# Two waits in the load queue, ahead of the later weights' transfers

## The diff under test

Ahead of the issue of the second keys' weights the queue now waits until the first values' weights have landed and until both transfers of the third token group have landed. Everything behind these waits in the queue is issued later; its order is the same.

```diff
@@ -338,6 +338,8 @@
             sp.dma_start(w01[:, DH:2 * DH], mem_w1).then_inc(w1_in, 16)
             window_in(2, PRE, T)
             sp.dma_start(xw[0:YB - S, T, :], window[S:YB, :]).then_inc(x_in[2], 16)
+            sp.wait_ge(v_in[0], 16)
+            sp.wait_ge(x_in[2], 32)
             sp.dma_start(keys_raw[1], in_rows[:, :, GW:2 * GW]).then_inc(k_last_in, 16)
             values_in(1)
             sp.dma_start(gam[:, :], mh_gamma).then_inc(gam_in, 16)
```

## The program it belongs to

```python
ss = rmsnorm(seq, store_norm_g)
keys, values = split(ss @ w_kv)                    # 8 heads of 128, chunks of 64 tokens
# per chunk and head: gradient of sum(mean((silu(k @ w0) @ w1 - v)**2) * lr) in w0 and w1
grads = vmap(grad(chunk_loss))((mem_w0, mem_w1), keys, lr, values)
momentum = scan(mom_gate, -grads)
updates  = scan(1 - decay, momentum)
q = rmsnorm(seq, retrieve_norm_g) @ w_q            # shifted by 63 tokens
vals = silu(q @ (mem_w0 + updates[0])) @ (mem_w1 + updates[1])
x = layernorm(seq + (rmsnorm(vals) * (gamma + 1) * gate) @ w_combine)
x = layernorm(x + fp4_linear(silu(fp4_linear(x, w_gate)) * fp4_linear(x, w_up), w_down))
```

## The kernel as it stood

| | before |
|---|---|
| time, median of 3 runs | 284.1 us (283.46 to 285.07) |
| the profiled execution's own time | 284.31 us |
| its span on the slowest core | 282.5 us (the others from 279.8) |
| granted TensorE clock, by core | 0.996 to 1.000 |
| TensorE matmul busy | 268.8 us, 95% |
| VectorE, ScalarE, GpSimd busy | 218.2, 142.6, 79.2 us |
| third token group, 512 KB: issued, then to landing | 8.32 us, 8.2 us |
| third token group, 64 KB: issued, then to landing | 8.79 us, 9.1 us |
| second keys' weights, 512 KB: issued, then to landing | 9.36 us, 10.8 us |
| second values' weights, 512 KB: issued | 11.94 us |
| `w_q`, the last of the later weights, 1024 KB: issued, then to landing | 22.61 us, 14.1 us |

### Its profile

The page is one execution under the profiler, slowest core; times in us unless marked ns, Lnnn a source line. Parts: engine busy times, 40 slices in busy tenths (PEclk is TensorE's granted clock), DMA queues, the critical chain, the costliest instruction groups (busy, mean ns, idle before and its releaser), DMA issues.

```text
span 282.5 us, 5527 instructions; the slowest of 8 cores (279.8 to 282.5 us)
## 1 busy us (share of the span) xinstructions
PE 268.8 (95%) x2098; PEld 237.5 (84%) x2098; DVE 218.2 (77%) x477; ACT 142.6 (50%) x346; POOL 79.2 (28%) x111
## 2 busy tenths in 40 slices
PE   7889999999989999899999999999999999998994
PEld 7668899999889999789999899989899996775762
DVE  0549897769987775694929989498976889899993
ACT  3766578977955661735262444526344342425430
POOL 4411110110202001051625615273352535320112
PEclk9999999999999999999999999999999999999999
DMA  4899802000000000000000000000000000000002
GB/s 102 154 285 264 276 8 74 2 0 2 0 2 0 2 3 0 2 0 2 0 2 0 2 1 2 0 2 0 2 1 2 1 2 0 2 0 0 1 2 74
DMA packets 8250, 9.04 MB, mean 32 GB/s; under 512 B 1888, under 2 KB 6688, under 8 KB 8224
## 3 DMA queue, kind: packets, MB, share of 16 engines
q1 hardware_dynamic: 8224, 8.69, 11.2%
HBM read 8.17 MB, written 0.52 MB: 31 GB/s over the span
## 4 chain that ended last, share of the span: by engine, by line
PE 65%; DVE 17%; issue 8%; ACT 4%; POOL 2%; DMA 2%; SPq 1%; POOLq 0%; DVEq 0%; ACTq 0%
PE bank L1284 12%; PE bank L1350 8%; PE bank L1317 7%; PE bank L1371 5%; PE bank L1383 5%; PE bank L1329 4%; PE bank L1420 4%; PE bank L1300 4%; PE bank L1323 4%; PE bank L1408 3%; PE bank L1394 3%; DMA wgu<-window 2%; DVE U L1019 2%; PE bank L1437 2%; DVE mom L1003 2%
## 5 line engine op out<-in xcount | busy, mean ns | idle before, releaser
L418 POOL TENSOR_TENSOR W<-U,w 128x512 f32<-128x512 f32 x32 | 41.0, 1280 | 33.7 <-DVE U L1019 33.7
L1019 DVE SCALAR_TENSOR_TENSOR U<-U,gates,mom 128x256 f32<-128x256 f32 x64 | 32.7, 551 | 0.0
L1284 PE MATMUL bank<-wkv_high,cur_high 128*128 128x512 f32 x64 | 28.1, 439 | 1.1 <-DVE wkv_low L797 0.5
L1003 DVE SCALAR_TENSOR_TENSOR mom<-mom,gates,bank 128x256 f32<-128x256 f32 x64 | 27.6, 470 | 0.4 <-PE bank L1420 0.4
L392 POOL CAST cur_high<-yT 128x256 fp32r<-128x256 f32 x10 | 5.4, 541 | 79.2 <-PE bank L1284 55.3
L1284 PE MATMUL bank<-wkv_low,cur_high 128*128 128x512 f32 x64 | 25.3, 395 | 0.0
L1284 PE MATMUL bank<-wkv_high,cur_low 128*128 128x512 f32 x64 | 25.2, 394 | 0.0
L1044 DVE SCALAR_TENSOR_TENSOR dh<-dsl,bank 128x512 f32<-128x512 f32 x12 | 8.2, 685 | 18.3 <-PE bank L1329 18.3
L1437 PE MATMUL bank<-wgu,raw_gate 128*128 128x320 f32 (+1 forms) x64 | 20.7, 464 | 0.6 <-ACT raw_gate L576 0.6
L400 POOL TENSOR_TENSOR vrs<-vss,neghalf 128x4 f32<-128x4 f32 x8 | 8.7, 1086 | 41.0 <-DVE vss L892 41.0
L561 ACT ACTIVATE W<-kk,token_weight 128x128 f32<-128x128 f32 x64 | 20.1, 389 | 0.0
(11 more groups left out here) (193 smaller groups left out, 673.8 us busy)
## 6 DMA issues: line engine op xcount, KB each, us to landing
W<-L_attn_w_kv SPq DMA_DIRECT2D x2, 512.0 KB, 9.0
mom<-L_attn_w_combine SPq DMA_DIRECT2D x1, 1024.0 KB, 14.1
wq<-L_attn_w_q SPq DMA_DIRECT2D x1, 1024.0 KB, 14.1
raw_down<-L_ffn_w_down SPq DMA_DIRECT2D x1, 704.0 KB, 12.3
raw_gate<-L_ffn_w_gate SPq DMA_DIRECT2D x1, 640.0 KB, 8.6
raw_up<-L_ffn_w_up SPq DMA_DIRECT2D x1, 640.0 KB, 8.1
W<-L_attn_w_kv SPq DMA_DIRECT2D x2, 256.0 KB, 5.6
wgu<-window SPq DMA_DIRECT2D x1, 512.0 KB, 8.2
```

Source lines behind the costliest of these rows:

```text
L418: nc.gpsimd.tensor_tensor(W_v[:, h:h + 2, c, :], u, w01[:, None, :].broadcast_to([P, 2, 2 * DH]), ALU.add).then_inc(pool_W, 1)
L1003: nc.vector.scalar_tensor_tensor(out=mom_v[:, h, :], in0=mom_v[:, h, :], scalar=gates_v[:, h, chunk:chunk + 1], in1=dW_bank[pair][c][:, e ...
L1019: nc.vector.scalar_tensor_tensor(out=u_new, in0=u_old, scalar=gates_v[:, H + h, chunk:chunk + 1], in1=mom_v[:, h, :], op0=ALU.mult, op1=AL ...
L1284: ins = mm(dst[:, :], cur_v[load % 2][x][:, k, :], w[y][:, k, c0:c0 + GW], start=(k == 0 and j == 0), stop=(stop and k == KD - 1 and j == ...
```

## On the chip

Run time stayed within half a per cent, down by 0.42%.

| | before | after |
|---|---|---|
| time, median of 17 runs each | 283.73 us (282.77 to 285.07) | 282.66 us (282.43 to 283.04) |
| ratio, 95% interval | | 0.9958 (0.9945 to 0.9971) |
| profiled execution: own time, span of the slowest core | 284.31, 282.5 us | 282.87, 281.1 us |
| spans of the other cores | 279.8 to 281.7 us | 279.0 to 280.5 us |

The change makes the kernel 1.07 us faster, 0.42%, and the runs lie closer together.

A forecast was written before the change was run, and what follows sets the result against it. TensorE sets the time over the whole span, but where the change acts the kernel waits for the third token group's data. 284.1 less 1.6 gained at the transposes is 282.5 us, range 281.6 to 284.0.

The forecast's parts named there:

- A gain over 0.5%: Whole kernel: the outcome of being faster by over 0.5%, given a chance of 0.51, against 0.44 for within 0.5%.
- the landing of the third group ends last in this stage: ScalarE squares the third token group only at 17.86, after idling 2.33 us; the chain ending last runs through GpSimd's scale.
- the group would land 1.9 us sooner: DMA load queue: only 0.52 MB of 1.05 MB moved was still wanted; alone it takes 1.8 us, landing near 16.0.
- TensorE can't take all of it: TensorE's chunk sums end about 19.25, so its prediction moves from 20.51 to about 19.3; transposes gain some 1.6 us.
- the gain goes to the end: From the transposes on, TensorE is busy without a break and carries the some 1.6 us to the kernel's end.
- 284.1 less 1.6: Whole kernel: the time before, less the gain at the transposes, gives 282.5 us.
- the later weights have slack: Later weights start some 7 us later; second values' weights, first used at 32.24, would be in by about 21 to 22.

The follow-up runs named there:

- the last: Kernel before, with only the second keys' weights issued ahead of the third token group and the rest waiting until it landed: 287.08 us, ratio 1.0026.

## Looking back

### Why the prediction was right, and where its terms were off

The forecast was 282.5 us, 1.6 less than 284.1, within 281.6 to 284.0; measured were 282.66 us after and 283.73 before, 1.07 less. That the time comes so near is partly luck: the 284.1 us was the median of three runs, 0.37 above that of 17, and the gain was put 0.5 us too high. A gain over 0.5% was held the likelier outcome, and 0.42% was measured. The main cause of the gain is that the 1 MB of the second head group's keys' and values' weights no longer moves while the third token group is in flight, so that ScalarE's squares of that group no longer wait on any core by more than 0.2 us, where the slowest core had waited 2.33 us. With the waits moved behind that 1 MB the kernel took 283.80 us, a ratio of 0.9992 to the kernel before, and five cores waited 0.6 to 2.0 us again. With all later weights held back to about 22 us it took 283.06 us, a ratio of 0.9958, the same as the change's.

- That the landing of the third group ends last in this stage, through the squares, GpSimd's scale, VectorE and the transposes: right. Over all cores whose clock stayed up, in the kernels before and after and in four variants of the queue's order, the time from the first keys' projection to the end is 271.35 us plus what the squares start later than about 6.6 us after that projection, to within 0.3 us.
- That the group would land 1.9 us sooner, from half of the bytes moved between 14.1 and 17.86 us being the later weights': the reading of the bytes was right, the size too small for the core it was read from. The packets of that stretch on core 1 of before hold 0.53 MB of tokens and 0.44 MB of the later weights. After the change the group lands 5.2 to 7.5 us after the first keys' projection, where core 1 of before had 9.0. The term took the stage ahead as it was, and core 1 was late there already: the group's first packet moved 4.3 us after the first keys' projection, at 13.12 us, against 1.0 to 1.8 us on the other cores of before and 1.0 to 3.5 us after, while the first packet of its own later weights moved only at 15.05. From 8 to 14 us it had moved 105 to 160 GB/s, against 245 from 10 to 12 and 325 from 12 to 14 us on the slowest core after. How much of that early part is the change's and how much chance is not shown.
- That TensorE can't take all of it: right for its first prediction, wrong for what reaches the end. Counted from the first keys' projection and on the same core, core 1, the first prediction starts 1.36 us sooner (forecast 1.2), the first transposes of the group 1.85 (forecast 1.6), and the first gradient sums 2.34 us. The path through GpSimd, VectorE and the transposes passes on the whole lateness, so a core as late as core 1 gains 2.3 us, not 1.6.
- That the gain goes to the end: right per core, since from the first gradient sums on every core takes 247.2 to 247.5 us.
- "284.1 less 1.6": this is the term that was mis-sized. The gain of the slowest core was taken for that of the chip. In the profiled execution of before, core 3 began its first keys' projection at 9.88 us, and with no lateness at all would have ended at 9.88 + 271.35 = 281.2, only 1.3 us ahead of core 1's 282.5 us. After the change the slowest core is the one with the latest first keys' projection, 9.76 us, and it ends at 281.1: what sets the time now is when the first weights arrive. The two errors, 1.6 for 2.3 on the core and one core for eight, partly cancel.
- That the later weights have slack: right. The second values' weights were used at 30.8 us with no wait, and even when issued from 21 to 23 us they cost nothing, though VectorE then waited 1.0 us for `gamma`.

The Trainium skill, "DMA: Bandwidth & Descriptors", section "Queues, rings and completion order", says that on each DMA engine descriptors are consumed in ring order, though a later one may finish its write before an earlier one. Read as if ring order alone counted, transfers issued behind the group would not delay it, and the change would bring nothing. The measured ratio of 0.9958, and 0.9992 with the 1 MB issued behind the group again, decide against that reading for the time to landing.

What stays open is how the 1 MB behind takes time from the group ahead: within one core's engines, or because all eight cores read memory at once and the fast ones' later weights slow the late one's group. For the first speaks that on every core of before 0.25 to 0.50 MB of the later weights had moved by the group's last packet, and that the group's packets took 4.7 us in the median, against 3.8 after the change and 4.9 with the 1 MB put beside it again. For the second speaks that from 12 to 14 us, counted from each core's own start, no core of before moved more than 247 GB/s, though its engines were 0.82 to 1.03 busy, while after the change, where two cores had little left to move (70 and 87 GB/s), two others moved 314 and 325. The program is the same on all cores, so no run here separates the two.

### What to carry to other kernels

- A transfer issued behind another is not free for the one ahead: here 1 MB issued behind a group that was needed soon still made it late. Let the queue wait for the needed transfer, if the later ones have slack, and read that slack from their first use.
- On eight cores, take the gain of a late arrival from all cores, each counted from a common event of its own program. What the slowest core gains is the chip's gain only down to the next core.
- Check whether a wait hides another: an arrival earlier than the engine is free for it (here 6.6 us after the first keys' projection) brings nothing more.

### What the runs showed of the hardware

- In one trace short waits were followed by a loss far larger than their length, through TensorE's clock. In the kernel with only the second keys' weights ahead, TensorE's idle time of 0.91 us up to 20.89 and of 0.33 and 0.20 us behind it was followed by a granted clock of 0.50 (1.2 GHz instead of 2.4) from about 23 to beyond 40 us, although TensorE was busy all the time from 24 us on; that core took 9.4 us longer to the end than core 7 of the same execution, with gaps of 0.83, 0.33 and 0.20 us and a full clock. So the gaps alone do not settle whether the clock falls, and what does is open. The Trainium skill, "TensorE: Matmul & The Clock Gate", section "What's actually happening", has the two levels at 1.2 and 2.4 GHz; the rows agree, at 0.50 and 1.00 of the granted clock.
- How long the lower clock stays differs: with 1 MB ahead of the group, TensorE of core 4 was idle from 20.04 to 24.39 us, fell to 0.50 between 22 and 23 us, and was back at 1.00 by 30 us; the core above was not, with 16 us of unbroken work at 0.50.
- The same signature, one core at a mean clock of 0.965 and near 292 us, stood in three of the 26 runs of the kernel before that were made beside the first variants (and on one core of a fourth, in which the other die's clock was down as well) and in two of the 14 beside the last. It stood in three of four runs with the 1 MB ahead of the group, in four of eleven with only the second keys' weights ahead, in one of ten with the waits behind the 1 MB, and in none of the 20 with the queue waiting for the group alone or for its transposes. In the 17 runs each of before and after that gave the result none came near 292 us. None of those of before was profiled, so a late third group may be behind them, but that is not shown, and with so few runs chance is not excluded. The ratios of before to after do not rest on them.
- First arrivals scatter by 2.5 us and their scatter stays: the first keys' projection starts between 7.4 and 9.9 us on the 16 cores of before and after, while from the first gradient sums on the cores agree within 0.3 us. With the group in time, the slowest core is the one that starts last (9.76 us, 281.1 us).
